# The order of the 36 products of a recurrence step on TensorE: group by group, or across the four column groups

### What does this kernel compute?

```python
def step(h, xt):                       # xt: one row of x @ Wi.T + bi
    h_new = jnp.tanh(xt + h @ Wh.T + bh)
    return (h_new, h_new)
_, hs = jax.lax.scan(step, h0, ...)    # 2048 steps of a vector of 1024
x = layernorm(x + hs)
x = layernorm(x + moe_ffn(x))          # 16 experts, 1024 -> 512 -> 1024
```

### What was edited?

The eight products over h are taken out of the loop over the column groups. The four xi products are issued first, one to each group; then, for each slice of h, four products follow, one to each group. The number of products, their operands, the accumulation order within each group, and all waits and signals stay as they are.

```diff
                                       lhsT=id_sb[:, r:r + 1],
                                       rhs=xi_stream[:, blkofs + 256 * g: blkofs + 256 * (g + 1)],
                                       start=True, stop=False, tile_position=(0, 32 * g))
-                            for kc in range(KC):
+                        for kc in range(KC):
+                            for g in range(4):
                                 mi = te.matmul(out=zb[par][32 * g:32 * g + 1, 0:256],
                                                lhsT=hstat[:, par * 8 + COLOF(kc): par * 8 + COLOF(kc) + 1],
                                                rhs=whT16[:, kc * D + 256 * g: kc * D + 256 * (g + 1)],
```

### What did one profiled run look like?

The page is one execution under the profiler, slowest core; times in us unless marked ns, Lnnn a source line. Parts: engine busy times, 40 slices in busy tenths (PEclk is TensorE's granted clock), DMA queues, the critical chain, the costliest instruction groups (busy, mean ns, idle before and its releaser), DMA issues. The chain is left out here.

```text
span 10639.5 us, 214596 instructions; the slowest of 8 cores (10607.2 to 10639.5 us)
## 1 busy us (share of the span) xinstructions
PE 7730.3 (73%) x96884; PEld 5023.2 (47%) x96884; DVE 1530.1 (14%) x5526; ACT 952.7 (9%) x2333; POOL 44.2 (0%) x56
## 2 busy tenths in 40 slices
PE   6777777777777777777777777777777754889885
PEld 3555555555555555555555555555555532333331
DVE  1000000000000000000000000000000035444445
ACT  0000000000000000000000000000000000000000
POOL 0000000000000000000000000000000000000000
PEclk8999999999999999999999999999999977999997
DMA  2000000000000000000000000000000002122120
GB/s 35 1 1 1 1 1 1 1 1 1 1 2 1 2 1 2 1 2 1 2 1 2 1 2 1 2 1 2 1 2 1 2 32 36 24 36 36 28 33 32
DMA packets 50426, 89.96 MB, mean 8 GB/s; under 512 B 2919, under 2 KB 36200, under 8 KB 47482
## 3 DMA queue, kind: packets, MB, share of 16 engines
q0 software_dynamic: 45888, 58.76, 3.6%
q1 hardware_dynamic: 3642, 17.48, 0.4%
HBM read 126.59 MB, written 8.39 MB: 13 GB/s over the span
## 5 line engine op out<-in xcount | busy, mean ns | idle before, releaser
L194 PE MATMUL zb<-whT,hstat 128*1 128x256 f16 x65536 | 5509.5, 273 | 0.0
L194 PEld LDWEIGHTS zb<-whT,hstat 128*1 128x1 f16 x65536 | 4020.1, 84 | 1100.2
L189 PE MATMUL zb<-xi_stream,id_sb 128*1 128x256 f16 x8192 | 2213.9, 270 | 1068.7 <-DVE buf_h L178 1066.1
L177 DVE CAST hstat<-tp 128x8 f16<-128x8 f32 x2048 | 340.9, 166 | 8020.8 <-PE tp L202 8020.8
L213 ACT ACTIVATE hsp<-zb 128x256 f16<-128x256 f32 x2048 | 784.8, 383 | 7733.8 <-PE zb L194 7733.8
L202 PE MATMUL tp<-sel_sb,hsp 128*32 128x4 f16 x16384 | 436.5, 170 | 1290.4 <-ACT hsp L213 1290.4
L189 PEld LDWEIGHTS zb<-xi_stream,id_sb 128*1 128x1 f16 x8192 | 648.3, 79 | 1198.5 <-issue 1198.5
L202 PEld LDWEIGHTS tp<-sel_sb,hsp 128*32 128x32 f16 x16384 | 307.1, 94 | 1835.1 <-issue 1835.1
L558 PE MATMUL dn<-act,wd 128*128 128x512 f16 x2048 | 486.3, 379 | 139.0 <-DVE act L600 123.7
L540 PE MATMUL ga<-u,wg 128*128 128x512 f16 x2048 | 501.0, 389 | 0.0
L546 PE MATMUL up<-u,wu 128*128 128x512 f16 x2048 | 491.0, 383 | 0.0
(11 more groups left out here) (109 smaller groups left out, 516.8 us busy)
## 6 DMA issues: line engine op xcount, KB each, us to landing
wg<-gpT POOLq DMA_DIRECT2D x16, 1024.0 KB, 11.5
wu<-upT POOLq DMA_DIRECT2D x16, 1024.0 KB, 16.8
wd<-dpT POOLq DMA_DIRECT2D x16, 1024.0 KB, 21.0
xbuf<-x_fm SPq DMA_DIRECT2D x8, 1024.0 KB, 4.8
outT<-och SPq DMA_DIRECT2D x8, 1024.0 KB, 3.9
x<-x_fm POOLq DMA_DIRECT2D x1, 4096.0 KB, 33.2
wiT<-wiT POOLq DMA_DIRECT2D x1, 2048.0 KB, 45.5
whT<-whT POOLq DMA_DIRECT2D x1, 2048.0 KB, 55.3
```

What stands on the lines that cost most here:

```text
L177: v.tensor_copy(out=hstat[:, (1 - par) * 8:(1 - par) * 8 + 8], in_=tp[par][:, :])
L189: te.matmul(out=zb[par][32 * g:32 * g + 1, 0:256], lhsT=id_sb[:, r:r + 1], rhs=xi_stream[:, blkofs + 256 * g: blkofs + 256 * (g + 1)], sta ...
L194: mi = te.matmul(out=zb[par][32 * g:32 * g + 1, 0:256], lhsT=hstat[:, par * 8 + COLOF(kc): par * 8 + COLOF(kc) + 1], rhs=whT16[:, kc * D + ...
```

### How long did it take before?

| | |
|---|---|
| measured time | 10697.78 us, median of 2 runs (10685.41 to 10710.15) |
| profiled execution | 10641.19 us |
| its span, slowest core | 10639.5 us (cores 10607.2 to 10639.5) |
| granted TensorE clock, mean | 0.975 to 0.979 |
| TensorE busy with products | 7730.3 us (73%) |
| VectorE busy | 1530.1 us (14%) |
| ScalarE busy | 952.7 us (9%) |
| products of the recurrence over Wh (line 194) | 65536, 273 ns each |
| products of the recurrence over xi (line 189) | 8192, 270 ns each |

### What was predicted before the run?

The recurrence's closed chain was taken to bound the kernel: each step falls from 4.15 to about 2.59 us, and 2048 x 1.56 = 3,195 us less gives near 7,500 us, range 7,200 to 8,800.

### Faster or slower?

The kernel now needs 13.1% less time.

| | before | after |
|---|---|---|
| median | 10653.79 us (10 runs) | 9253.77 us (11 runs) |
| ratio to before | 1 | 0.8694, 95% interval 0.8665 to 0.8723 |
| span of the slowest core in the profiled execution | 10639.5 us | 9233.5 us |
| mean granted clock of the cores | 0.975 to 0.979 | 0.589 to 0.590 |

What follows compares the result with a forecast made beforehand.

Steps and rivals of the forecast that it cites:

- the chain: In the recurrence, each of 2,048 steps is one closed chain of 4.15 us, of which 1.36 us stays untouched.
- nine slots: A step's 36 products, interleaved over four column groups, take 1.13 us in place of 2.79.
- issue and contention: In a step's products, issuing 36 pairs may add about 0.1 us; four wide streams might disturb each other.
- The full-clock step: One recurrence step at the unchanged clock becomes about 2.59 us, 1.56 us less than before.
- the two-stream case: In the products, only two wide streams run at full rate: 18 slots save 0.65 us a step, total 9,370 us.
- the case of the lower clock: Lower activity drops the clock to 1.2 GHz: slots of 0.21 us, step about 3.6 us, total near 9,600 us.
- the main case: In the recurrence, four groups run together with slots of 0.107 us, saving 3,195 us: near 7,500 us.

### Why was the prediction wrong in size and right in direction?

The prediction gave 7,500 us, range 7,200 to 8,800; the kernel took 9,254 us. The main cause of the measured outcome is a pair. Running the four column groups at once cut the 36 products of a step from 24 slots to nine (a slot is the interval at which products of one group start, 0.107 us at the full clock), but TensorE's granted clock read 0.50 in place of 1.00 from the second or third step to the end of the recurrence, so that each slot doubled: 2.79 us became 2.09, and not 1.16. Keeping the new order and adding three unused products per step, which filled TensorE's idle time, brought the clock back to 1.00, the products to 1.15 us and the kernel to 7,615 us.

**Right: the chain.** The prediction said that a step is one closed chain, of which 1.36 us are not touched. After, that part is 1.38 us, even at half the clock (the small transposes went from a median of 166 ns to 175). The step went from 4.15 to 3.47 us, and 0.68 x 2048 = 1,393 us is the whole of the 1,400 us by which the kernel became faster.

**Right: nine slots.** It counted 24 slots before, because a product of the next group starts while three of the old one are waiting, and forecast nine when interleaved, 1.13 us at full clock. The first step of the kernel after ran at clock 1.00 and took 1.16 us; at 0.50 the second product of each group starts 0.17 us after the first, seven more slots of 0.214 us follow, and the last product lasts 0.42 us: 2.09 us, as measured. The Trainium skill, in "TensorE: Matmul & The Clock Gate", Part 3, says that tiles at different positions run concurrently in one array; the trace agrees, with 36 products that would take 3.9 us one by one, 0.107 us apart, done in 1.16 us.

**Right: issue and contention do not bind.** It allowed 0.1 us for issuing 36 pairs and priced a case in which only two of four streams run at full rate. With the products of a step done three times over, each round of 36 took 0.98 us: four streams ran at full rate. The full-clock step was put at 2.59 us, and with the idle time filled it measured 2.53. The time alone would not have told this: the two-stream case was priced at 9,370 us, nearer to the measured 9,254 than the case of the lower clock at 9,600. The first step at 1.16 us and the rounds of 0.98 us tell them apart.

**Wrong: the clock in the main case.** The step that failed is "nine slots, eight intervals of 0.107 us": 0.107 us is the slot at clock 1.00, a value read from the rows of before and carried over into a kernel in which TensorE does the same work in far less time and then waits for ScalarE and VectorE. The clock is not a constant of the stage; the change itself moved it. 2.09 - 1.16 = 0.93 us a step, 1,905 us over 2,048 steps, somewhat more than the 1,754 us by which the forecast was short. The rest went the other way: the step at full clock would be 2.54 us, 0.05 shorter than forecast (some 100 us in all), and the kernel before measured 10,654 us over ten executions, 44 less than the 10,698 that the forecast started from.

**Seen, but weighed too lightly.** A drop to 1.2 GHz was named, with a step of 3.6 us and 9,600 us, outside the range. It is what happened, at 3.47 us and 9,254 us; its time was too high mostly because slower transposes were added that hardly came. The trace of before could not say whether the clock would fall. It did show that the share of the part of a step without products would grow, from 1.36 us of 4.15 to 1.36 of the forecast 2.59, and with that the range should have reached up to this case. The Trainium skill, in "TensorE: Matmul & The Clock Gate", Part 1, says that "the default state is throttled, and activity releases the throttle"; the runs here agree, with 0.50 in the recurrence of the kernel after and 1.00 with three unused products per step added.

**It is the idle time, not the four groups.** With the order of before and six extra tanh in each step, which only make TensorE wait 1.66 us longer, the clock read 0.70 on average and the kernel took 17,645 us, some 3,600 more than the added wait explains. With four groups at once and three times the products the clock read 1.00. With two groups interleaved at a time the products took 1.70 us, the clock read 1.00, and the kernel took 8,395 us in the profiled execution (8,564 in the median): more slots than the kernel after, and faster.

**What stays open.** In the kernel after, the clock fell on all eight cores in the first few steps, near two long pauses of TensorE (2.51 and 1.92 us) that occur once, and never came back. With two groups at a time six of the eight cores fell there too, and all six were back at 1.00 by 140 us. With three times the products one core began at 0.50 and was at 1.00 within its first step. So the steady steps of the kernel after, with one round of 36 products each, don't bring a low clock back up, and more work in each does; whether they would have kept a high one, no run here shows, since none of its cores entered them at 1.00 for more than a step or two. Why the old order with its added wait went to and fro between the two levels (0.70) while the kernel after stayed at 0.50 is open too.

### What carries over to other kernels?

Products into different column groups overlapped only where they were issued close together: nine in a row to the same group left two groups overlapping, and issuing them by turns gave all four. When a change packs TensorE's work inside a latency chain, price it at both levels of the clock, since the wait that is left may cost the clock. If it does, useful or even unused products in the idle time can repay more than they cost, as here 1.6 ms for three of them per step. Look at the granted clock of the stage, not at the busy share: in 400 us of the recurrence TensorE was busy for 67% at clock 0.50 in the kernel after, and for 62% at clock 1.00 with two groups interleaved at a time, since the lower clock makes the same work last longer.

### What did the runs show of the hardware that had not been expected?

- The clock can stay at 0.50 for a whole stage without any long pause of TensorE: for 7,117 us in the kernel after, in which the timeline of a step shows TensorE idle for 0.51 us and for 0.64 us. No wait of TensorE in this stretch was longer than 0.9 us; two longer pauses (2.51 and 1.92 us) lie in front of it.
- Products to different column groups don't start strictly in program order. Before, the first product of the next group starts after six of nine of the old, 0.55 us after the old group's first; with two groups interleaved at a time, after twelve of 18. Had each start waited for all earlier ones, the nine-in-a-row order would have had one slot of overlap at each of three changes of group, 33 slots and not 24. The Trainium skill, in "TensorE: Matmul & The Clock Gate", Part 3, says that matmuls are strictly in order in start and end. These traces don't agree as to the starts of different column groups; the ends in them are modelled and don't tell.
- Small work hardly feels the clock: the transposes' median was 166 ns in the kernel before and 175 ns in the kernel after, at 1.00 and at 0.50, and everything in a step beside the 36 products 1.36 and 1.38 us.
